# The routing stage of an attention and mixture-of-experts kernel, rewritten for exactly 16 pairs of batches

## The chip, the cores and the metric

The kernel runs on one core of a Trainium2 chip. The metric is the device time of one execution in microseconds (us); lower is better. PE is TensorE (matmuls), DVE is VectorE, ACT is ScalarE, POOL is GpSimd and SP is SyncE, which here only issues DMAs.

## The reference, cut to what matters

```python
x = x + xattn(ctx, ctx, layernorm(x))        # 32 batches of 256 rows x 256; 77 context rows per batch
h = rms_norm(layernorm(x)) * norm_w
rw, sel = top_k(softmax(h @ Wg.T), 2)        # each row goes to 2 of 8 experts
# rows are sorted by (batch, expert); in each such segment a gated slot attention runs over the rows in order,
# with q = swish(h @ Wq.T) shared, and k, v, f from the expert's own weights
out = sum over the two experts of rw * o     # then rms_norm, @ Wo.T
x = x + out
```

## The kernel before, in words

The kernel has three stages. The **routing stage** does the cross attention, both norms, the query projection, the choice of two experts, and computes for every row the place in a sorted table `rows_d` in HBM to which it is scattered (once for each of its two experts). A short **table** stage then works out which expert each block of 128 sorted rows belongs to. The **chunk stage** runs the slot attention over 135 blocks of 128 rows, and a last stage sums the two experts' results and projects them. The change touches the routing stage alone.

The routing stage works on a pair of batches at a time: 16 pairs (`NG`), each of 4 tiles of 128 rows (`TG`). Each engine runs its own function `pair(i, u)`, whose order is written out by hand, and one turn of it holds different steps of several pairs. `at(k)` gives the pair `m = i - k` that a step works on and the buffer `w` of two that it uses. A helper `turns` runs the first six turns as straight code, turns 6 to 15 as a hardware loop of two turns, and the remaining ones as straight code. In the loop, waits and addresses are computed in registers. Semaphores connect the engines: a step waits for a count and raises one.

What one pair does, in the order of the data:

- SP (`load`) brings x twice, as `XS` (two buffers, L274) and as the resident `X1` (L278), and the context `CTX` (L283). ACT starts three DMAs of 2 MB each for the expert weights `W` in its turns 0 to 2 (L894).
- PE transposes `XS`, multiplies context and folded weights (`KQ`, L611 and L614), gets scores (L636, L652), values (`VO`, L644) and the attention result (L660, L664). DVE takes the statistics of `X1` (L1105, L1200), POOL makes the inverse root `RS1 = VE1 ** -0.5` (L381, L383), and DVE scales the scores with it (`SS`, L1221).
- DVE adds the result into `X1` (L1095) and takes statistics again (L1132, L1176); POOL makes `CO2` and `MB2` from them (L432 to L439); ACT writes the normed row into `ROW` (L887), which has two slots. The wait of L887 is for the scatter of the pair that used the slot before.
- PE transposes `ROW` (rank and `qg` follow: L570 to L572, L588, L594), ACT forms the swish pieces, DVE the routing masks (`MASK`, L1209, L1213), the positions (`POSK`, L1230) and the indices `IDX` (L1250). PE's rank product of a pair needs `MACC`, a running count that POOL adds up (L389, L425).
- POOL scatters the pair with 8 indirect DMAs, each of 128 rows of 516 floats (L420), one after another behind a wait for `IDX`. It also multiplies one sixteenth of `W` by the norm weights per turn (L400).

After the last pair PE makes one product for the final counts (L678), DVE fills the tables, SP writes padding rows, and SP's first load of sorted rows (`X`, L317) waits for all of it and for all scatters.

Of the kernel before, what the change touches and what calls it, by code (L numbers as in the profile page):

```python
# [11 lines left out]
P = 128  # L12
# [42 lines left out]
def hold(eng, sem):  # L55

    eng.sem_inc(sem, 1)
# [13 lines left out]

def xattn_gsa_moe(nc, x, ctxT, wk, wq, wv, woT, bqc, bvc, bo, nwc, wqgT, wfkvT, gwc, fwoT, out):
    with ExitStack() as ctx:
# [5 lines left out]
        def sem(*names):  # L79
# [18 lines left out]
        mhalf = sb("mhalf", [P, TG])  # L98
# [43 lines left out]
        MV1 = sb("MV1", [P, 2, TG, 2])  # L142
# [10 lines left out]
        MV2 = sb("MV2", [P, 2, TG, 2])  # L153
        VE2 = sb("VE2", [P, TG])
        NM2 = sb("NM2", [P, TG])
        CO2 = sb("CO2", [P, 2, TG])
        MB2 = sb("MB2", [P, 2, TG])
        ROW = sb("ROW", [P, 2, TG, RW])
# [66 lines left out]
        sem("d_w0", "d_w1", "d_w2", "d_W", "d_x0", "d_x1", "d_xs0", "d_xs1", "d_c0", "d_c1", "d_pad", "d_scat0", "d_scat1", "d_padw",  # L225
            "d_row0", "d_row1", "d_o0", "d_o1", "d_oc0", "d_oc1", "d_oc2", "d_oc3",
            "d_out0", "d_out1", "d_out2", "d_out3")
        sem("iota", "cmem", "csel", "cumT", "halves", "foldq", "foldw", "foldg", "m_ps", "m1", "m2", "wb", "cb")
        sem("m1c", "vo_cb", "kq_ps", "kq", "vo_ps", "vo", "bn1", "stat1", "ve1", "rstd1", "xnT_ps", "xnT", "s_ps", "soft",
            "p", "sump", "ri", "pT_ps", "pT", "attn_ps", "x1", "bn2", "stat2", "ve2", "comb", "y", "yT_ps", "yT", "qg_ps",  # L230
            "lg", "siga", "sigb", "lsq", "rowq", "route", "d21", "cbcn", "ce", "macc", "rank_ps", "idx", "base", "turn")
# [9 lines left out]
        def phase_a_over(eng):  # L241

            for name, per in (("rank_ps", 1), ("attn_ps", 2), ("qg_ps", 2), ("s_ps", 2), ("pT_ps", 1), ("xnT", 2), ("yT", 2),
                              ("pT", 1), ("siga", 4), ("sigb", 4), ("idx", 1), ("rowq", 2), ("ri", 1), ("cbcn", 1),
                              ("ce", 1), ("d21", 1)):
                eng.wait_ge(S[name], per * NG)
            eng.wait_ge(S["base"], 1)
            eng.wait_ge(S["macc"], 2 * NG)
            eng.wait_ge(S["comb"], 2 * NG)
            for u in range(2):  # L250
                eng.wait_ge(S[f"d_scat{u}"], 64 * NG)
# [3 lines left out]
        def _(sp):  # L255
# [7 lines left out]
            before, before2 = sp.alloc_register("before"), sp.alloc_register("before2")  # L263

            def load(m, u):

                if isinstance(m, int):
                    nb, nx = m - 1, 2 * m - 2
                else:
                    sp.reg_add(before, m, -1)  # L270
                    sp.reg_mul(before2, before, 2)
                    nb, nx = before, before2
                wait(sp, S["xnT_ps"], nx)
                sp.dma_start(XS[:, u].rearrange("p (b t) d -> p b (t d)", b=2),  # L274
                             x[bass.ds(m * 2 * T, 2 * T), :].rearrange("(b p t) d -> p b (t d)", b=2, t=TPB))\
                    .then_inc(S[f"d_xs{u}"], 16)
                for x2 in range(2):
                    sp.dma_start(X1[:, bass.ds(m * TG + x2 * TPB, TPB), :],  # L278
                                 x[bass.ds(m * 2 * T + x2 * T, T), :].rearrange("(p t) d -> p t d", t=TPB))\
                        .then_inc(S[f"d_x{u}"], 16)  # L280
                wait(sp, S["kq_ps"], nb)
                wait(sp, S["vo_ps"], nb)
                sp.dma_start(CTX[:, u], ctxT[bass.ds(m * P, P), :].rearrange("p (k b n) -> p k b n", k=KT, b=2))\  # L283
                    .then_inc(S[f"d_c{u}"], 16)

            load(0, 0)
            load(1, 1)
            sp.dma_start(gcol[:, :], gwc).then_inc(S["d_w2"], 16)
            sp.dma_start(GW[:, :, :], fwoT.rearrange("(k p) n -> p k n", p=P)).then_inc(S["d_w2"], 16)
            turns(sp, 2, 4, NG, NG, load)  # L290
# [47 lines left out]
        def _(g):  # L338
# [8 lines left out]
            g.wait_ge(S["cmem"], 6)  # L347
# [20 lines left out]
            g.wait_ge(S["cmem"], 7)  # L368
            g.memset(PADR[:, CU_:CU_ + 1], 0.0).then_inc(S["zero"], 1)

            def pair(i, u):

                def at(k):
                    return i - k, (u + k) % 2, within(i, k, NG + k)

                m, w, on = at(0)
                if on:
                    wait(g, S["soft"], 3 * m - 5)
                    wait(g, S["stat1"], m + 1)
                    hold(g, S["turn"])  # L380
                    g.tensor_scalar(VE1[:, :], MV1[:, w, :, 1], 1.0, EPS, ALU.mult, ALU.add).then_inc(S["ve1"], 1)  # L381
                    wait(g, S["ve1"], m + 1)
                    g.tensor_tensor(RS1[:, w, :], VE1[:, :], mhalf[:, :], ALU.pow).then_inc(S["rstd1"], 1)  # L383
                m, w, on = at(3)
                if on:
                    wait(g, S["macc"], 2 * m)
                    wait(g, S["rank_ps"], m - 1)
                    wait(g, S["route"], 15 * m + 13)
                    g.tensor_tensor(MACC[:, w, 1, :], MACC[:, w, 0, :], MASK[:, 0, 1, :], ALU.add).then_inc(S["macc"], 1)  # L389
                m, w, on = at(2)  # L390
                if on:
                    wait(g, S[f"d_scat{w}"], 64 * (m - w))
                    hold(g, S["turn"])
                    g.tensor_copy(ROW[:, w, :, CB_:CN_ + 1], BNT[:, bass.ds(m * TG, TG), :]).then_inc(S["cbcn"], 1)
                m, w, on = at(3)
                if on:
                    wait(g, S["d_W"], 48)
                    wp = W[:, w, bass.ds((m - w) * (WPC // 2), WPC)]
                    hold(g, S["turn"])
                    g.tensor_tensor(wp, wp, vtmp[:, 2, w:w + 1].broadcast_to([P, WPC]), ALU.mult).then_inc(S["foldw"], 1)  # L400
                m, w, on = at(3)
                if on:
                    wait(g, S["route"], 15 * m + 4)
                    hold(g, S["turn"])
                    g.tensor_scalar(ROW[:, w, :, CE_], KEY[:, 0, :], -1.0, float(E), ALU.mult, ALU.add)\
                        .then_inc(S["ce"], 1)
                    wait(g, S["route"], 15 * m + 7)
                    g.tensor_tensor(D21[:, bass.ds(m * TG, TG)], M2v[:, :], M1v[:, :], ALU.subtract)\
                        .then_inc(S["d21"], 1)
                    wait(g, S["cbcn"], m + 1)  # L410
                    wait(g, S["ce"], m + 1)
                    wait(g, S["idx"], m + 1)
                    for x2 in range(2):
                        wait(g, S["y"], 2 * m + 1 + x2)
                        wait(g, S["rowq"], 2 * m + 1 + x2)
                        hold(g, S["turn"])
                        for k in range(2):
                            for t in range(TPB):
                                j = x2 * TPB + t
                                g.indirect_dma_start(rows_d, bass.IndirectOffsetOnAxis(  # L420
                                    ap=IDX[:, w, k * TG + j:k * TG + j + 1], axis=0), ROW[:, w, j, :], None)\
                                    .then_inc(S[f"d_scat{w}"], 16)
                    wait(g, S["macc"], 2 * m + 1)
                    wait(g, S["rank_ps"], m)
                    g.tensor_tensor(MACC[:, 1 - w, 0, :], MACC[:, w, 1, :], MASK[:, 1, 1, :], ALU.add)\  # L425
                        .then_inc(S["macc"], 1)
                m, w, on = at(1)
                if on:
                    wait(g, S["y"], 2 * m - 2)
                    wait(g, S["stat2"], m + 1)  # L430
                    hold(g, S["turn"])
                    g.tensor_scalar(VE2[:, :], MV2[:, w, :, 1], 1.0 + EPS, EPS * EPS, ALU.mult, ALU.add)\  # L432
                        .then_inc(S["ve2"], 1)
                    g.tensor_scalar(NM2[:, :], MV2[:, w, :, 0], -1.0, 0.0, ALU.mult, ALU.add)\
                        .then_inc(S["ve2"], 1)
                    wait(g, S["ve2"], 2 * m + 2)
                    g.tensor_tensor(CO2[:, w, :], VE2[:, :], mhalf[:, :], ALU.pow).then_inc(S["comb"], 1)
                    wait(g, S["comb"], 2 * m + 1)
                    g.tensor_tensor(MB2[:, w, :], NM2[:, :], CO2[:, w, :], ALU.mult).then_inc(S["comb"], 1)  # L439

            turns(g, 0, 6, NG, NG + 3, pair)
# [94 lines left out]
        def _(pe):  # L536
# [22 lines left out]
            def pair(i, u):  # L559

                def at(k):
                    return i - k, (u + k) % 2, within(i, k, NG + k)
# [925 lines left out]
```

## Time and profile before

| | us |
|---|---|
| median of 3 runs | 1762.31 (1759.89 to 1767.55) |
| the profiled execution, its own time | 1757.14 |
| its span, first to last instruction | 1755.0 |
| routing stage, first matmul of pair 0 to first sorted-row load | 17 to 366 |
| chunk stage and what follows | 366 to 1755 |

The profiled execution's time is its span and 2.1 us around it. All rows below are from that execution; their times count from the start of the span.

### The profile page before, as it was taken

To read this page: it belongs to the slowest core of one execution; us is meant where nothing else is said; L and a number is where in the kernel's file an instruction comes from. 1 tells how busy PE (TensorE), PEld (TensorE's weight loads), DVE (VectorE), ACT (ScalarE), POOL (GpSimd) and SP (SyncE) were. 2 spreads that over 40 slices of the span, in tenths; PEclk is the share of its full clock that TensorE was granted. 3 is DMA by queue.
4 is the path that set the end of the run, shared out by engine and by line. 5 is a ranking of instruction groups with operands and counts; after the bars stand their busy time and mean duration, and the time that the engine had idled before them with its cause. 6 is when DMAs were issued, how large, how long until landed. Compare 5 with 4: busy or idle time off the path is not lost.

```text
span 1755.0 us, 45886 instructions
## 1 busy us (share of the span) xinstructions
PE 1621.4 (92%) x11915; PEld 1334.6 (76%) x11916; DVE 1234.3 (70%) x3456; ACT 1035.2 (59%) x2542; POOL 863.5 (49%) x2029
## 2 busy tenths in 40 slices
PE   7788987259999999999999999999999999999698
PEld 6677765138888888888888888888888888888576
DVE  4566666337777777777777777777777777777587
ACT  2565655136666666666666666666666666666354
POOL 2476767515444444454454454454454444544333
PEclk9898988579999999999999999999999999999899
DMA  8454553221111111111111111111111111111187
GB/s 299 137 200 171 192 198 135 114 73 47 36 45 45 36 45 43 38 45 41 40 45 38 44 45 36 45 45 36 45 45 36 45 45 36 45 36 45 55 286 255
DMA packets 66754, 144.31 MB, mean 82 GB/s; under 512 B 9920, under 2 KB 13632, under 8 KB 65952
## 3 DMA queue, kind: packets, MB, share of 16 engines
q1 hardware_dynamic: 44576, 77.71, 15.2%
q0 software_dynamic: 16720, 51.53, 7.7%
q10 hardware_dynamic: 5424, 14.68, 2.2%
q8 instruction: 14, 0.23, 0.1%
q14 instruction: 20, 0.16, 0.0%
HBM read 79.75 MB, written 64.13 MB: 82 GB/s over the span
## 4 chain that ended last, share of the span: by engine, by line
PE 82%; POOL 5%; issue 5%; DVE 4%; DMA 2%; ACT 1%; SPq 1%; DVEq 0%; ACTq 0%; POOLq 0%
PE ps L809 14%; PE ps L538 13%; PE ps L760 8%; PE ps L779 6%; PE ps L800 6%; PE ps L744 5%; PE ps L797 5%; PE ps L735 4%; PE ps L776 4%; PE ps L786 4%; POOL rows_d L420 4%; PE ps L752 3%; PE ps L788 3%; PE ps L588 2%; PE ps L836 2%
## 5 line engine op out<-in xcount | busy, mean ns | idle before, releaser
L809 PE MATMUL ps<-W,XT 128*128 x540 | 263.3, 610 | 1.0 <-ACT XT L974 0.9
L466 POOL TENSOR_TENSOR FAC<-EF 128x2 f32<-128x2 f32 x135 | 26.8, 198 | 407.9 <-ACT EF L982 407.9
L490 POOL DMA_INDIRECT exp_d<-OV,IDO x135 | 147.5, 1093 | 103.7 <-issue 90.0
L968 ACT ACTIVATE SG<-LS 128x256 f32<-128x256 f32 x135 | 56.3, 417 | 200.8 <-DVE LS L1398 200.8
L1381 DVE SCALAR_TENSOR_TENSOR ST<-SP_,CONT,ps 64x256 f32<-64x256 f32 x270 | 129.4, 479 | 52.6 <-PE ps L735 48.2
L420 POOL DMA_INDIRECT rows_d<-ROW,IDX x128 | 125.3, 979 | 73.6 <-issue 73.6
L760 PE MATMUL ps<-W,XT 128*128 x540 | 153.3, 407 | 0.0
L800 PE MATMUL ps<-KV,TM 128*128 128x64 f32 x1080 | 151.2, 263 | 0.0
L779 PE MATMUL ps<-SIN,AM 128*128 128x64 f32 x1080 | 150.4, 262 | 0.0
L996 ACT ACTIVATE SP_<-ST,FAC 128x256 f32<-128x256 f32 x270 | 122.4, 500 | 37.1 <-PE ps L800 36.8
L809 PEld LDWEIGHTS ps<-W,XT 128*128 128x128 f32 x540 | 92.9, 192 | 66.5 <-issue 66.5
L800 PEld LDWEIGHTS ps<-KV,TM 128*128 128x128 f32 x1080 | 143.3, 193 | 0.0
L779 PEld LDWEIGHTS ps<-SIN,AM 128*128 128x128 f32 x1080 | 142.4, 192 | 0.0
L1363 DVE COPY QVGT<-ps 128x256 f32<-128x256 f32 x135 | 57.3, 425 | 112.7 <-PE ps L538 112.6
L1005 ACT ACTIVATE AB<-ps 128x512 f32<-128x512 f32 x135 | 80.6, 597 | 84.3 <-PE ps L809 84.3
L980 ACT ACTIVATE EN<-ps 128x256 f32<-128x256 f32 x135 | 51.9, 384 | 123.2 <-PE ps L788 123.2
L797 PE MATMUL ps<-SP_,QVM 128*128 128x128 f32 x540 | 123.2, 310 | 0.9 <-issue 0.9
L776 PE MATMUL ps<-HK,QTM 128*128 128x128 f32 x540 | 112.0, 289 | 2.2 <-POOL QTM L506 1.2
L760 PEld LDWEIGHTS ps<-W,XT 128*128 128x128 f32 x540 | 92.2, 190 | 23.8 <-issue 0.6
L974 ACT ACTIVATE XT<-ps 128x512 f32<-128x512 f32 x135 | 78.2, 579 | 46.2 <-PE ps L538 45.4
L538 PE MATMUL ps<-ident,X 128*128 128x128 f32 x540 | 81.6, 274 | 24.9 <-DMA X<-rows_d 24.8
L1341 DVE TENSOR_TENSOR OV<-ps,RIN 128x256 f32<-128x256 f32 x135 | 57.3, 425 | 64.6 <-PE ps L800 64.5
(227 smaller groups left out, 4556.6 us busy)
## 6 DMA issues: line engine op xcount, KB each, us to landing
X<-rows_d SPq DMA_DIRECT2D x135, 258.0 KB, 2.6
W<-exp_d SPq DMA_DIRECT2D x64, 256.0 KB, 4.1
XS<-in_x SPq DMA_DIRECT2D x16, 512.0 KB, 4.8
X<-in_x SPq DMA_DIRECT2D x32, 256.0 KB, 4.6
out<-W ACTq DMA_DIRECT2D x32, 256.0 KB, 4.6
W<-in_wfkvT ACTq DMA_DIRECT2D x3, 2048.0 KB, 9.0
rows_d<-PADR SPq DMA_DIRECT2D x16, 258.0 KB, 2.5
CTX<-in_ctxT SPq DMA_DIRECT2D x16, 154.0 KB, 2.6
```

The source lines that it names most:

```text
L420: g.indirect_dma_start(rows_d, bass.IndirectOffsetOnAxis(ap=IDX[:, w, k * TG + j:k * TG + j + 1], axis=0), ROW[:, w, j, :], None)\
L490: g.indirect_dma_start(exp_d, bass.IndirectOffsetOnAxis(ap=IDO[:, w, :], axis=0), OV[:, w, :], None).then_inc(S[f"d_o{w}"], 16)
L538: tr = lambda o, i, n=P: nc.tensor.transpose(o, i, ident[0:n, 0:n])
L744: last = mm(ps[:, 4 + b, pr * P:(pr + 1) * P], KST[HD * b:HD * b + HD, w, 2 + pr, :], QVGT[HD * b:HD * b + HD, w, pr, :], start=True, stop ...
L760: last = mm(ps[:, 7, 0:D], XT[:, w, k, :], W[:, k, bass.ds(e * (3 * D) + 2 * D, D)], start=(k == 0), stop=(k == KT - 1))
L776: mm(ps[:, 1, pr * P:(pr + 1) * P], QTM[:, w, pr, :], HK[:, w, pr, :], start=True, stop=True)
L779: last = mm(ps[:, 1, h * HD:(h + 1) * HD], AM[:, w, h, :], SIN[:, w, h * HD:(h + 1) * HD], start=False, stop=True, skip_group_check=True)
L797: mm(ps[:, 2, pr * P:(pr + 1) * P], QVM[:, w, pr, :], SP_[:, w, pr, 1, :, :], start=True, stop=True)
L800: last = mm(ps[:, 2, h * HD:(h + 1) * HD], TM[:, w, h, :], KV[:, w, 1, h, :], start=False, stop=True, skip_group_check=True)
L809: last = mm(ps[:, 6, :], XT[:, w, k, :], W[:, k, bass.ds(e * (3 * D), 2 * D)], start=(k == 0), stop=(k == KT - 1))
L996: last = A(SP_[:, w, pr], ST[:, pr], ACT.Copy, scale=FAC[:, w, pr:pr + 1])
L1381: V.scalar_tensor_tensor(out=ST[q, :, :, h, :].rearrange("p a k d -> p (a k) d"), in0=SP_[q, w, :, :, h, :].rearrange("p a k d -> p (a k) ...
```

## The change

The routing stage is written as straight code for 16 pairs, turns 0 to 20, without the hardware loop and without registers in waits and addresses. The steps of a pair are spread over more turns (a pair's last four scatters are now five turns after its first step, before three), and the order of steps within a turn is new on PE, ACT, DVE and POOL.

- `XS` is gone: PE's transposes read `X1`, and x is loaded once. `CTX` and `ROW` have three slots in place of two.
- POOL's two inverse roots with their four helper operations are gone. ACT forms them as `exp(-0.5 * ln(var + eps))`: four operations on 128x4 values per pair; DVE forms `MB2`.
- The scatters of a pair are split: tiles 2 and 3 in turn m+4, tiles 0 and 1 in turn m+5, ahead of the next pair's tiles 2 and 3.
- `MACC` is added up in one go, ahead of the scatters.
- `W` is loaded by SP in 8 pieces, each behind the loads of an odd pair, in place of three DMAs of 2 MB from ACT.
- Some PSUM banks serve other steps, and some semaphores are merged or split.

The core of the diff; the order of PE, ACT and DVE is in the words above and in the prediction:

```diff
-        XS = sb("XS", [P, 2, TG, D])
-        CTX = sb("CTX", [P, 2, KT, 2, K])
+        CTX = sb("CTX", [P, 3, KT, 2, K])
-        ROW = sb("ROW", [P, 2, TG, RW])
+        ROW = sb("ROW", [P, 3, TG, RW])
...
+                if m % 2:
+                    e = m // 2
+                    wait(sp, S["foldw"], 2 * e - 2)
+                    sp.dma_start(W[:, :, e * WPC:(e + 1) * WPC], wfkvT[:, :, e * WPC:(e + 1) * WPC])\
+                        .then_inc(S[f"d_W{e % 2}"], 16)
...
# POOL, the whole turn after
+            def pair(i):
+                m, on = i - 2, 2 <= i < NG + 2
+                if on:
+                    wait(g, S[f"d_W{m // 2 % 2}"], 16 * (m // 4 + 1))
+                    wp = W[:, m % 2, (m // 2) * WPC:(m // 2 + 1) * WPC]
+                    g.tensor_tensor(wp, wp, vtmp[:, 2, m % 2:m % 2 + 1].broadcast_to([P, WPC]), ALU.mult)\
+                        .then_inc(S["foldw"], 1)
+                m, on = i - 3, 3 <= i < NG + 3
+                if on:
+                    wait(g, S[f"d_scat{m % 3}"], 128 * (m // 3))
+                    g.tensor_copy(ROW[:, m % 3, :, CB_:CN_ + 1], BNT[:, m * TG:(m + 1) * TG, :])\
+                        .then_inc(S["cbcn"], 1)
+                m, on = i - 4, 4 <= i < NG + 4
+                if on:
+                    wait(g, S["routex"], 10 * m + 10)
+                    g.tensor_tensor(MACC[:, m % 2, 1, :], MACC[:, m % 2, 0, :], MASK[:, 0, 1, :], ALU.add)\
+                        .then_inc(S["macc"], 1)
+                    g.tensor_tensor(D21[:, m * TG:(m + 1) * TG], M2v[:, :], M1v[:, :], ALU.subtract)\
+                        .then_inc(S["d21"], 1)
+                    wait(g, S["macc"], 2 * m + 1)
+                    g.tensor_tensor(MACC[:, 1 - m % 2, 0, :], MACC[:, m % 2, 1, :], MASK[:, 1, 1, :], ALU.add)\
+                        .then_inc(S["macc"], 1)
+                m, on = i - 5, 5 <= i < NG + 5
+                if on:
+                    wait(g, S["rowq"], 2 * m + 2)
...
+                m, on = i - 4, 4 <= i < NG + 4
+                if on:
+                    wait(g, S["slot"], 3 * m + 3)
+                    wait(g, S["rowq"], 2 * m + 1)
+                    wait(g, S["cbcn"], m + 1)
+                    wait(g, S["ce"], m + 1)
...
# ACT: the inverse roots
+                    wait(act, S["stat2"], m + 1)
+                    A(VE2[:, :], MV2[:, :, 1], ACT.Ln, bias=epsc[:, 1:2], scale=1.0 + EPS)\
+                        .then_inc(S["comb"], 1)
...
+                    A(CO2[:, m % 2, :], VE2[:, :], ACT.Exp, scale=-0.5).then_inc(S["comb"], 1)
+                    A(RS1[:, m % 2, :], VE1[:, :], ACT.Exp, scale=-0.5).then_inc(S["rstd1x"], 1)
...
+                    A(VE1[:, :], MV1[:, :, 1], ACT.Ln, bias=epsc[:, 0:1]).then_inc(S["rstd1"], 1)
# ACT: a slot of ROW is written when the scatter of the pair three before has landed
+                    wait(act, S[f"d_scat{m % 3}"], 128 * (m // 3))
+                    for j in (2, 3):
+                        last = A(ROW[:, m % 3, j, 0:D], X1[:, m * TG + j, :], ACT.Identity,
+                                 bias=MB2[:, m % 2, j:j + 1], scale=CO2[:, m % 2, j:j + 1])
```

The steps that follow the `rowq` and `ce` waits on POOL are four indirect DMAs each, as before. PE's turn after holds, by pair: values (i-3), first scores (i-2), the transpose of the probabilities (i-3), second scores (i-2), x transpose (i-1), attention (i-3), `ROW` transpose (i-4), attention (i-3), `ROW` transpose and first `qg` (i-4), rank (i-5), second `qg` (i-4), x transpose (i-1), `KQ` (i).

## Rows read from the trace of the kernel before

**Rows 1.** The page's first line.
```profile
span 1755.0 us, 45886 instructions
```
**Rows 2.** Stretches: length, busy us of each engine (instructions), granted clock, DMA.
```profile
17.20:48.56 31.36, 28.07 (x174) 24.59 (x173) 17.72 (x67) 13.09 (x27) 5.37 (x11) 0.95 0.86 312
48.56:62.06 13.50, 13.50 (x88) 12.03 (x87) 11.72 (x48) 10.90 (x23) 4.92 (x11) 1.00 0.30 92
62.20:333.24 271.04, 212.17 (x1115) 178.67 (x1113) 161.96 (x654) 150.17 (x304) 189.66 (x290) 0.84 0.47 170
365.84:1660.00 1294.16, 1281.42 (x10125) 1051.92 (x10125) 955.71 (x2435) 814.20 (x2026) 619.17 (x1620) 0.99 0.14 41
```
**Rows 3.** POOL in order of time: start, us, what; idle before it.
```profile
62.20 1.27 POOL L420 DMA_INDIRECT rows_d<-ROW,IDX  x1 [3.99 <-issue]
...
201.49 0.19 POOL L432 TENSOR_SCALAR VE<-MV 128x4 f32<-128x4 f32 x1
...
204.71 0.20 POOL L389 TENSOR_TENSOR MACC<-MACC,MASK 128x8 f32<-128x8 f32 x1
...
205.00 1.46 POOL L400 TENSOR_TENSOR W<-W,vtmp 128x768 f32 x1
...
208.64 1.11 POOL L420 DMA_INDIRECT rows_d<-ROW,IDX  x1 [1.61 <-issue]
...
218.62 0.21 POOL L425 TENSOR_TENSOR MACC<-MACC,MASK 128x8 f32<-128x8 f32 x1
...
264.27 1.10 POOL L420 DMA_INDIRECT rows_d<-ROW,IDX  x1 [1.61 <-issue]
...
281.70 1.11 POOL L420 DMA_INDIRECT rows_d<-ROW,IDX  x1 [1.61 <-issue]
...
333.24 1.03 POOL L420 DMA_INDIRECT rows_d<-ROW,IDX  x1 [1.23 <-issue]
```
**Rows 4.** DVE in order of time: the indices of the same pair.
```profile
207.43 0.16 DVE L1250 CAST IDX<-IDF 128x8 int32<-128x8 f32 x1
```
**Rows 5.** PE in order of time: start, us, what; idle before it.
```profile
48.56 1.22 PE L611 MATMUL ps<-CTX,M 128*128 128x154 f32 x8
...
62.06 1.22 PE L611 MATMUL ps<-CTX,M 128*128 128x154 f32 x8
...
96.85 0.63 PE L538 MATMUL ps<-ident,ROW 128*128 128x128 f32 x4 [1.12 <-ACT ROW L887]
...
99.04 3.52 PE L588 MATMUL ps<-WQG,YT 128*128 128x264 f32 x8
...
204.72 0.66 PE L538 MATMUL ps<-ident,ROW 128*128 128x128 f32 x4 [0.29 <-ACT ROW L887]
...
207.12 1.95 PE L588 MATMUL ps<-WQG,YT 128*128 128x264 f32 x8
```
**Rows 6.** ACT in order of time: a row write that waited for its slot.
```profile
222.50 2.08 ACT L887 ACTIVATE ROW<-X,MB,CO 128x256 f32 x4 [4.83 <-DMA rows_d<-ROW,IDX]
```
**Rows 7.** Waits of the stretch 62.2 to 333.24: total us, times, longest us.
```profile
ACT ROW L887 <- DMA rows_d<-ROW,IDX: 27.1, 7, 9.1
```
**Rows 8.** Groups of the whole span on ACT: count, busy us, mean ns.
```profile
L982 ACT ACTIVATE EF<-ps 128x4 f32<-128x4 f32 x135 | 22.7, 168 | 0.0
```
**Rows 9.** POOL in the chunk stage, in order of time.
```profile
907.54 1.09 POOL L490 DMA_INDIRECT exp_d<-OV,IDO  x1 [0.65 <-issue]
```
**Rows 10.** POOL in the last straight turns, in order of time.
```profile
319.83 0.97 POOL L420 DMA_INDIRECT rows_d<-ROW,IDX  x1 [2.10 <-issue]
```
**Rows 11.** PE's last product of the routing stage, and SP's first load of sorted rows.
```profile
343.41 0.60 PE L678 MATMUL ps<-MACC,ones 128*128 128x8 f32 x2 [11.86 <-POOL MACC L425]
...
365.84 1.47 SPq L317 DMA_DIRECT2D X<-rows_d  x2
```
**Rows 12.** DMA issues of the routing stage: count, KB each, median us to landing.
```profile
XS<-in_x SPq DMA_DIRECT2D x16, 512.0 KB, 4.8
W<-in_wfkvT ACTq DMA_DIRECT2D x3, 2048.0 KB, 9.0
```

More of the change, by code:

```diff
@@ L241, in phase_a_over @@
         def phase_a_over(eng):
[L243 to L246, printed above, removed]
+            for name, count in PAIR_ENDS:
+                eng.wait_ge(S[name], count * NG)
             eng.wait_ge(S["base"], 1)
[L248 to L251, printed above, removed]
+            for u in range(3):
+                eng.wait_ge(S[f"d_scat{u}"], 128 * len(range(u, NG, 3)))
         @block.sync
@@ L288, in _ @@
+            for m in range(NG):
+                load(m)
             sp.dma_start(gcol[:, :], gwc).then_inc(S["d_w2"], 16)
             sp.dma_start(GW[:, :, :], fwoT.rearrange("(k p) n -> p k n", p=P)).then_inc(S["d_w2"], 16)
-            turns(sp, 2, 4, NG, NG, load)
             sp.wait_ge(S["zero"], 3)
@@ L367, in _ @@
             g.wait_ge(S["zero"], 2)
-            g.wait_ge(S["cmem"], 7)
+            g.wait_ge(S["cmem"], 9)
             g.memset(PADR[:, CU_:CU_ + 1], 0.0).then_inc(S["zero"], 1)
[L371 to L376, printed above, removed]
+            def pair(i):
+                m, on = i - 2, 2 <= i < NG + 2
                 if on:
[L378 to L384, printed above, removed]
-                if on:
[L386 to L390, printed above, removed]
-                if on:
[L392 to L395, printed above, removed]
-                if on:
[L397 to L401, printed above, removed]
-                if on:
[L403 to L409, printed above, removed]
@@ new lines, in pair @@
+                m, on = i - 5, 5 <= i < NG + 5
+                if on:
+                    wait(g, S["rowq"], 2 * m + 2)
+                    for k in range(2):
+                        for j in (0, 1):
+                            g.indirect_dma_start(rows_d, bass.IndirectOffsetOnAxis(
+                                ap=IDX[:, m % 2, k * TG + j:k * TG + j + 1], axis=0), ROW[:, m % 3, j, :], None)\
+                                .then_inc(S[f"d_scat{m % 3}"], 16)
+                m, on = i - 4, 4 <= i < NG + 4
@@ L441, in _ @@
-            turns(g, 0, 6, NG, NG + 3, pair)
+                    hold(g, S["turn"])
+                    for k in range(2):
+                        for j in (2, 3):
+                            g.indirect_dma_start(rows_d, bass.IndirectOffsetOnAxis(
+                                ap=IDX[:, m % 2, k * TG + j:k * TG + j + 1], axis=0), ROW[:, m % 3, j, :], None)\
+                                .then_inc(S[f"d_scat{m % 3}"], 16)
+                m, on = i - 3, 3 <= i < NG + 3
+                if on:
+                    wait(g, S["routex"], 10 * m + 1)
+                    g.tensor_scalar(ROW[:, m % 3, :, CE_], KEY[:, 0, :], -1.0, float(E), ALU.mult, ALU.add)\
+                        .then_inc(S["ce"], 1)
@@ L443, in chunk @@
+            for i in range(NG + 5):
+                pair(i)
             def chunk(c, u):
@@ L676, in _ @@
+            for i in range(NG + 5):
+                pair(i)
             pe.wait_ge(S["macc"], 2 * NG)
-            pe.wait_ge(S["route"], 15 * NG)
-            mm(ps[:, 5, 0:E], ones[:, :], MACC[:, 0, 0, :], start=True, stop=True).then_inc(S["base"], 1)
+            pe.wait_ge(S["slot"], 3 * NG)
+            mm(ps[:, 3, 0:E], ones[:, :], MACC[:, 0, 0, :], start=True, stop=True).then_inc(S["base"], 1)
             pe.wait_ge(S["tables"], 1)
             pe.wait_ge(S["csel"], 4)
-            pe.wait_ge(S["cumT"], 1)
@@ L884, in normed @@
                     hold(act, S["turn"])
[L885 to L888 removed]
+                    for j in (2, 3):
+                        last = A(ROW[:, m % 3, j, 0:D], X1[:, m * TG + j, :], ACT.Identity,
+                                 bias=MB2[:, m % 2, j:j + 1], scale=CO2[:, m % 2, j:j + 1])
@@ L889, in normed @@
                     last.then_inc(S["y"], 1)
-                four = lambda ap: ap.rearrange("p (t k n) -> p t k n", t=TPB, k=KT)
-                if isinstance(i, int) and i < 3:
-                    q = i * E * D
-                    act.dma_start(W[:, :, q:q + E * D], wfkvT[:, :, q:q + E * D])\
-                        .then_inc(S["d_W"], 16)
-                m, w, on = at(0)
+                    wait(act, S[f"d_scat{m % 3}"], 128 * (m // 3))
+                    for j in (0, 1):
+                        last = A(ROW[:, m % 3, j, 0:D], X1[:, m * TG + j, :], ACT.Identity,
+                                 bias=MB2[:, m % 2, j:j + 1], scale=CO2[:, m % 2, j:j + 1])
@@ L953, in pair @@
                     wait(act, S["qg_ps"], 2 * m + 2)
-                    A(LG[:, TPB:TG, :], ps[:, 0:2, D:D + E], ACT.Copy).then_inc(S["lg"], 1)
-                    ln1p(m, 0, "a")
-            turns(act, 0, 6, NG, NG + 3, pair)
+                    A(LG[:, 0:TPB, :], ps[:, 4:6, D:D + E], ACT.Copy).then_inc(S["lg"], 1)
+            for i in range(NG + 5):
+                pair(i)
             def chunk(c, u):
@@ L1133, in pair @@
-                m, w, on = at(3)
-                if on:
-                    wait(dve, S["d21"], m)
-                    wait(dve, S["lg"], 2 * m + 2)
-                    V.tensor_reduce(M1v[:, :], lg, AX, ALU.max).then_inc(S["route"], 1)
-                m, w, on = at(0)
+                    wait(dve, S["bn1"], 2 * m + 2)
+                    wait(dve, S["rstd1"], m)
+                    hold(dve, S["turn"])
+                    for j in range(TG):
+                        last = V.bn_aggr(MV1[:, j, :], BN1[:, j, :])
@@ new lines, in pair @@
+                    last.then_inc(S["stat1"], 1)
+                m, on = i - 4, 4 <= i < NG + 4
+                if on:
+                    wait(dve, S["routex"], 10 * m + 6)
+                    V.tensor_reduce(KEY[:, 1, :], EQ1[:, :, :], AX, ALU.max).then_inc(S["routex"], 1)
+                m, on = i - 1, 1 <= i < NG + 1
+                if on:
+                    wait(dve, S["s_ps"], 2 * m + 2)
+                    wait(dve, S["rstd1x"], m + 1)
+                    for j in range(TG):
+                        last = V.scalar_tensor_tensor(out=SS[:, j, :], in0=ps[:, 6, j * K:(j + 1) * K], scalar=RS1[:, m % 2, j:j + 1],
+                                                      in1=KQ[:, m % 2, 2, j // TPB, :], op0=ALU.mult, op1=ALU.add)
+                    last.then_inc(S["soft"], 1)
@@ L1254, in step @@
+            for i in range(NG + 5):
+                pair(i)
             def step(ins):
```

717 lines of the change are left out of this document (338 added, 379 removed).

## The prediction

> **What bounds the kernel now.** I read the page first, for the span of 1755.0 us [rows 1]; its profiled execution took 1757.14. Shares of busy time over the whole span say little here, because three quarters of it is another stage. So the second view is the busy times by stretch [rows 2]. From 365.84 on PE is busy 1281 of 1294 us at the full clock: that stage is PE's, and no line of it changes. From 62.20 to 333.24, in the routing stage, no engine is full: POOL 190 of 271 us, PE 212 at a mean granted clock of 0.84. These 271 us are 15 periods between the first and the sixteenth group of scatters [rows 3], so a pair costs 18.07 us.
>
> The third view is POOL in order of time [rows 3], which shows what a period is made of. In the shortest periods, 264.27 to 281.70, a pair takes 17.43 us and POOL waits once, 1.61 us, for the indices. Eight indirect DMAs run from 208.64 to 218.62, 9.98 us; from 201.49 to 204.71, 3.22 us, POOL makes the two inverse roots. The scores wait for the second root, the indices for the scores that stand ahead of them on DVE, and POOL's next scatters for the indices: `IDX` ends at 207.59 [rows 4] and the DMA starts 1.05 us later. So POOL's own work and DVE's answer to it form the loop. In longer periods ACT waits for a slot of `ROW` until a scatter has landed: 27.1 us in 7 times [rows 7]; at 222.50 it starts 3.9 us after the last issue has ended [rows 6, 3].
>
> What the stage could do is seen in one turn, 48.56 to 62.06 [rows 2, 5]: every step of four pairs but the scatters, in 13.50 us, PE busy throughout at clock 1.00 (2.4 GHz), DVE 11.7, ACT 10.9.
>
> **The change part by part.**
>
> *POOL.* A pair loses the stretch of 3.22 us. Its first group of four scatters now belongs to the pair before, whose indices have long been written, so the wait of 1.61 before the first DMA falls to what a DMA behind plain arithmetic shows, 0.65 [rows 9]: 0.96 less. 17.43 - 3.22 - 0.96 = 13.25; with 0.1 for the second `MACC`, which waits for the first, POOL needs 13.4 us. The second group waits for `IDX` of its own pair; it stands behind about 5 us of other scatters, and if the indices are later than these, it costs up to 1.05 us. I take 0.
>
> *PE.* The products are the same; a transpose of `X1` is as large as one of `XS`. So PE needs 13.5 us per pair at the full clock [rows 2], and PE and POOL meet within 0.1 us. DVE gains one operation of 128x4 in place of none, about 0.2 us on 11.7. ACT gains four on 128x4 at 0.168 each [rows 8], 0.7 on 10.9, and waits in its order between them: below 13.5 both. The roots leave the loop: the scores' root is formed a turn ahead of them.
>
> *Slots of `ROW`.* The second half of a pair's scatter is issued in POOL's turn m+5 and the slot written in ACT's turn m+6. Behind that half POOL has four DMAs (5.0), the `CE_` operation, the multiplication of `W` (1.46 [rows 3]) and a copy, about 7.0 us, until the next `MACC`; ACT comes to the slot some 2.8 us ahead of that `MACC` (two updates of `X1`, mask operations and a row write lie between). So 4.2 us are left for a landing that took 3.9. I take 0; with a landing of 5.5 us, ACT comes 1.3 us late and PE's `ROW` transposes, the next in its queue, about 1 us late.
>
> *DMAs.* 16 loads of `XS` go, and three of 2 MB from ACT [rows 12] become eight on SP's queue, each behind the loads of an odd pair and a wait for POOL's multiplication of an earlier piece. Behind that wait stands the next pair's x, needed two turns later, so it costs nothing; without that cover, 4.8 us once per late load [rows 12]. Up to 48.56 the DMA share was 0.86 [rows 2], so the filling may gain: 0 to 5 us, I take 0.
>
> *Straight code.* The six straight turns with scatters before show two gaps that no wait of the code explains: 2.10 before 319.83 where 0.30 is usual [rows 10], and 3.99 before 62.20 where about 1.7 would be explained by the indices. That is 2 us in 2 of 6 turns, 0.7 per turn. I take this for every turn; the ends are 0 and, if each engine had its own gap in every turn, 8. The Trainium skill (Runtime: NRT & Kernel Launch, Instruction fetch mechanics) has straight code streamed with the crossing of a block mostly hidden, and taken branches as what stalls. By it the 0.7 would be 0 and the time 9 us less; the row of 2.10 us lies in straight code, so I keep it.
>
> *A pair, then:* 13.5 + 0.7 + 0.3 for the idle that even a good turn shows at the `ROW` transpose [rows 5] = 14.5 us.
>
> *Filling.* By the orders, the first scatters come in PE's turn 5 in place of turn 4, but turns 0 to 3 hold less: `KQ` alone, then with x transposes, scores, attention. With PE's pieces of the 13.5 (`KQ` 1.7, x 0.9, scores 1.8, values to attention 4.0, `ROW` and `qg` 4.4, rank 0.7) turns 0 to 4 sum to 30 us, 32 with `KQ` of turn 0 at the lower clock (1.2 GHz); with 2 for waits turn 5 starts at 17 + 34 = 51, and its indices are 12 us into it. First scatters at 63, against 62.2.
>
> *Ending.* Pair 12 comes 12 x 14.5 = 174 later, at 237; pair 13 after 13.4, pairs 14 and 15 after 11.9 each, since `W` is done: 274. The last indices come about 4 earlier (they need the `MACC` that stands in front of the two groups): 270. The final product no longer waits for POOL's last DMAs, only for the indices and `MACC`. From it to the first load of sorted rows it was 365.84 - 343.41 = 22.4 us [rows 11], so the chunk stage starts at 292.4. The last scatter (274 + 10.6 + 3.9 = 288.5) has landed by then; were it later, each us would count.
>
> 365.84 - 292.4 = 73.4 us saved: 1757.1 - 73.4 = 1683.7. The median stood 5.2 us above the profiled execution, so 1689. One us per pair is worth 12 to 13 us.
>
> **The rivals.**
>
> *PE's clock falls each turn.* At 96.85 PE had idled 1.12 us, and its next `qg` block took 3.52 us against 1.95 in the turn at 204.72 with an idle of 0.29 [rows 5]. If the waits of a turn come in one piece of that size, a pair costs 13.5 + 1.1 + 1.6, with 0.3 for slower transposes 16.5 us: 2 x 13 = 26 us more, 1715. For it speaks that PE and POOL are equally long and that PE waits for POOL at one place, the rank. Against it, that the rank stands behind some 9 of the turn's 13.5 us of matmuls and needs only the masks and two additions. The Trainium skill (TensorE: Matmul & The Clock Gate, A second HAM failure mode: psum-queue depth-cycling) says that cycling through PSUM banks leaves short idles between groups of matmuls, and that the clock then swings; all eight banks are reused within a turn here. By that rule it is this case and 1715; the trace agrees in turns such as that at 96.85 and disagrees in those at 48.56 and 204.72.
>
> *No change: the slot still holds.* If scatters land as late as in the worst wait (9.1 us, [rows 7]) in every turn, ACT comes 9.1 - 4.2 = 4.9 us late and PE cools behind it: 14.5 + 4.9 + 0.6 = 20 us, about 1760. Against it: less is loaded, and the case read above took 3.9.
>
> *Slower: gaps in straight code.* If the 2 us gap comes on every engine in every turn at different places, all of them on PE's path, a pair costs 13.5 + 8 = 21.5, 7 more than forecast: 91 us, 1780. It decides from about 20.8 us per pair, that is 7 us of gaps. Against it: the turn 48.56 to 62.06 was straight code and had none on PE.
>
> **How the numbers follow.** Engines meet, 13.5 to 15.5 us per pair, 1677 to 1702: 0.70. The clock falls, up to 17 us, 1702 to 1722: 0.21. Slot: 0.05. Gaps: 0.04. The prediction is 1689. Below 1677 lies only a faster filling, 5 us: 1672. The range 1672 to 1722 takes in the first two cases and leaves about 1 in 10 out. Half a per cent, 9 us, is about what a measurement of this kernel can tell from no change. Faster 0.92, same 0.04, slower 0.04.
>
> **What would show it.** Right: scatter groups 14 to 15 us apart; POOL's periods without idle of more than 0.7 in front of the first group; PE's mean clock near 1.00 from turn 5 on; the first load of sorted rows at about 292; the chunk stage of the same length as before. Wrong: ACT's `ROW` waiting for scatters every turn; `qg` blocks of 3 us; gaps put down to issue in the middle of a group; the second group waiting for `IDX`; or a chunk stage that has become longer.

## The result and the profile after

The changed kernel takes 1673.88 us (1670.58 to 1673.98, 4 runs) against 1763.38 for the kernel before beside it: ratio 0.9487, 95% interval 0.9463 to 0.9511. 1689 was predicted, in a range of 1672 to 1722. The profiled execution took 1673.87.

The busy times by stretch of the changed kernel, as in [rows 2]: length, busy us of PE, PEld, DVE, ACT and POOL (instructions), granted clock, DMA share, GB/s.

```profile
span 1671.8 us, 44572 instructions
...
17.91:48.44 30.53, 30.52 (x205) 28.31 (x206) 22.94 (x89) 17.51 (x41) 0.89 (x3) 0.94 0.27 89
48.44:193.10 144.66, 144.66 (x947) 129.44 (x946) 132.93 (x540) 123.59 (x286) 106.22 (x146) 1.00 0.67 231
193.10:258.48 65.38, 46.91 (x229) 38.10 (x229) 39.83 (x159) 40.07 (x90) 45.47 (x65) 0.82 0.47 179
282.32:1580.00 1297.68, 1280.76 (x10125) 1050.32 (x10125) 955.74 (x2435) 814.34 (x2026) 619.54 (x1620) 0.99 0.14 41
```

From 48.44 to 193.10 lie eleven turns, most of them of 13.15 us, in which PE is never idle, at clock 1.00; in [rows 2] it was 212 of 271 us at 0.84. That makes PE the engine that sets the period; no_fold tests it. PE's product of the final counts (the base product) and SP's first load of sorted rows:

```profile
258.48 0.56 PE L662 MATMUL ps<-MACC,ones 128*128 128x8 f32 x2 [0.86 <-DVE IDX L1226]
```
```profile
282.32 15.20 SPq L316 DMA_DIRECT2D X<-rows_d  x3
```

The first load starts at 282.32 against 365.84 before, 83.5 us earlier, and the span is 83.2 shorter: what follows is as long as it was.

POOL in order of time in one turn of the changed kernel answers to [rows 3]:

```profile
152.74 0.96 POOL L400 DMA_INDIRECT rows_d<-ROW,IDX  x1 [0.30 <-DVE IDX L1226]
154.00 0.96 POOL L412 DMA_INDIRECT rows_d<-ROW,IDX  x1 [0.30 <-issue]
...
157.80 0.96 POOL L412 DMA_INDIRECT rows_d<-ROW,IDX  x1 [0.30 <-issue]
158.83 0.20 POOL L418 TENSOR_SCALAR ROW<-KEY 128x4 f32<-128x4 f32 x1
159.11 1.47 POOL L378 TENSOR_TENSOR W<-W,vtmp 128x768 f32<-128x768 f32 x1
160.52 0.19 POOL L383 COPY ROW<-BNT 128x8 f32<-128x8 f32 x1
161.57 0.36 POOL L388 TENSOR_TENSOR MACC<-MACC,MASK 128x8 f32<-128x8 f32 x1 [0.86 <-DVE MASK L1161]
...
162.41 1.06 POOL L400 DMA_INDIRECT rows_d<-ROW,IDX  x1 [0.16 <-issue]
...
175.29 1.06 POOL L400 DMA_INDIRECT rows_d<-ROW,IDX  x1 [0.16 <-DVE ROW L1171]
```

From 162.41 to 175.29 POOL works without a wait, 12.88 us. That is less than PE needs, so in other turns it waits 0.86 for `MASK`. The second group (L412) follows the first after the usual 0.30: the indices are there.

In turn 16, the first without a new pair, the pattern breaks. ACT, PE, POOL and SP there:

```profile
199.45 1.09 ACT L893 ACTIVATE ROW<-X,MB,CO 128x256 f32<-128x256 f32 x2 [2.33 <-DMA rows_d<-ROW,IDX]
```
```profile
200.59 1.11 PE L519 MATMUL ps<-ident,ROW 128*128 128x128 f32 x4 [1.95 <-ACT ROW L893]
...
204.06 3.40 PE L614 MATMUL ps<-WQG,YT 128*128 128x264 f32 x8
```
```profile
211.52 0.96 POOL L412 DMA_INDIRECT rows_d<-ROW,IDX  x1 [4.93 <-DVE IDX L1226]
```
```profile
184.26 7.12 SPq L292 DMA_DIRECT2D rows_d<-PADR  x8
```

The slot of `ROW` is late once, by 2.33 us. PE idles 1.95 us for it, its granted clock is 0.50 from 200.5 to 204.0 and 0.57 in the `qg` block behind, which takes 3.40 us in place of 1.95, and POOL's second group waits 4.93 us for its indices. Some 15 us earlier SP had begun to issue all eight padding stores (2.1 MB). The DMA share from 184 to 199 is 1.02, so the DMA engines are full.

### The profile page after: what moved, and what is told of

Its sections match the earlier page's. It is cut to its first block, busy times and chain, and to the rows that moved or that the text cites. A ratio compares the mean times of both kernels' runs of the same rounds, so it can differ in the third digit from the quotient of the medians.

```text
span 1671.8 us, 44572 instructions
## 1 busy us (share of the span) xinstructions
PE 1589.0 (95%) x11915; PEld 1313.4 (79%) x11916; DVE 1239.2 (74%) x3472; ACT 1042.2 (62%) x2606; POOL 820.1 (49%) x1935
## 4 chain that ended last, share of the span: by engine, by line
PE 88%; DVE 3%; issue 3%; DMA 2%; POOL 2%; SPq 1%; ACT 1%; DVEq 0%; ACTq 0%; POOLq 0%
PE ps L792 14%; PE ps L519 14%; PE ps L743 8%; PE ps L762 6%; PE ps L783 6%; PE ps L727 5%; PE ps L780 5%; PE ps L718 5%; PE ps L759 4%; PE ps L769 4%; PE ps L735 3%; PE ps L771 3%; PE ps L614 2%; PE ps L633 1%; PE ps L819 1%
## 5 line engine op out<-in xcount | busy, mean ns | idle before, releaser
L447 POOL TENSOR_TENSOR FAC<-EF 128x2 f32<-128x2 f32 x135 | 26.8, 199 | 407.0 <-ACT EF L960 407.0
L519 PE MATMUL ps<-ident,X 128*128 128x128 f32 x668 | 101.4, 275 | 26.8 <-DMA X<-rows_d 26.8
L519 PEld LDWEIGHTS ps<-ident,X 128*128 128x128 f32 x668 | 83.9, 144 | 43.0 <-DMA X<-rows_d 26.0
L1371 DVE TENSOR_TENSOR AM<-ps,MSK 128x512 f32<-128x512 f32 x135 | 93.4, 692 | 11.9
```

Of the source, the lines that this page charges most:

```text
L519: tr = lambda o, i, n=P: nc.tensor.transpose(o, i, ident[0:n, 0:n])
L1371: V.tensor_tensor(AM[:, w].rearrange("p (a b) n -> p b a n", b=2), ps[:, 0:2, 0:256].rearrange("p b (a n) -> p b a n", a=2), MSK[:, w].uns ...
```

## The experiments

Each kernel was timed beside runs of the kernel before on the same chip.

| kernel | built on | median us | ratio to before (95%) |
|---|---|---|---|
| no_fold | after | 1669.61 | 0.9469 (0.9454 to 0.9485) |
| pow_back | after | 1696.04 | 0.9620 (0.9604 to 0.9637) |
| unsplit | after | 1746.55 | 0.9911 (0.9894 to 0.9928) |
| two_slots | after | 1865.16 | 1.0589 (1.0571 to 1.0607) |
| xs_back | after | 1671.77 | 0.9496 (0.9480 to 0.9511) |
| w_act | after | 1673.74 | 0.9503 (0.9488 to 0.9519) |
| roots_only | before | 1762.79 | 1.0004 (0.9990 to 1.0018) |
| straight | before | 1765.77 | 1.0011 (0.9997 to 1.0024) |
| straight3 | before | 1745.92 | 0.9897 (0.9882 to 0.9912) |
| straight3_roots | before | 1715.09 | 0.9728 (0.9713 to 0.9742) |
| pads_spread | after | 1668.44 | 0.9468 (0.9454 to 0.9482) |
| pads_count | after | 1665.14 | 0.9446 (0.9433 to 0.9458) |

**Who sets the period: no_fold.**

```diff
-  g.tensor_tensor(wp, wp, vtmp[...].broadcast_to([P, WPC]), ALU.mult)
+  g.tensor_tensor(wp[:, 0:8], wp[:, 0:8], vtmp[...].broadcast_to([P, 8]), ALU.mult)
```

> The changed kernel with POOL's multiplication of W cut from 768 columns to 8, so most of W is left without the norm weights (that part of the computation is left out). It takes about 1.4 us out of POOL's 12.85 us of work per pair and nothing else. Theory that PE sets the period after the change (13.15 us per turn, PE never idle from 48.4 to 193.1): the turns stay at 13.15 and the time stays within 4 us of 1674. Rival that POOL is the bound, or equal with PE: 1.3 us per pair go, 16 us in all, about 1657. The DVE operations on MASK that took 1.43 and 0.93 us where they lay beside POOL's work, against 0.18 and 0.16 elsewhere, should all be short if POOL's long operation is what stretches them.

With 1.4 us less on POOL, PE's turns stay at 13.15 us:

```profile
61.16 1.89 PE L546 MATMUL ps<-M,CTX 128*77 128x256 f32 x8
...
74.31 1.89 PE L546 MATMUL ps<-M,CTX 128*77 128x256 f32 x8
```

PE is the bound. Of the 4 us that went, the profiled execution shows most in the draining turns (16 to 20, without a new pair), where PE waits for POOL: the base product moved by 3.4, from 258.48 to 255.09, and 0.6 of that was there at the start of turn 16.

**The roots back on POOL: pow_back.** The four operations, as POOL had them, stand between its two groups of scatters; ACT's four go.

> The changed kernel with the two inverse roots back on POOL (four operations between its two groups of scatters) and gone from ACT; the new order, three slots and all else stay. Theory that POOL at 12.85 us stands just under PE's 13.15 and that the roots' 3.2 us would make it the bound: 16.0 to 16.4 us per pair, PE idle 3 us a turn and cooling in some, 1674 + 12.5 x 3 = 1711 to 1722. Rival that the new order alone is what counts and the roots lie in slack: 1674 to 1680.

A pair cost 15.27 us on POOL (rank products at 86.42, 101.67, 116.96), not 16.0: the roots' stretch is 2.4 us here. PE waited 1.87 for `MACC` every second turn and its clock fell behind it, to 0.55 from 117.70 to 121.40. Two of its rows show that (the same `qg` block at 102.36, at clock 1.00, took 2.03):

```profile
116.96 0.41 PE L637 MATMUL ps<-MACC,ones 128*128 128x32 f32 x2 [1.87 <-POOL MACC L388]
...
117.70 3.65 PE L648 MATMUL ps<-WQG,YT 128*128 128x264 f32 x8
```

22 us in all: the mechanism was right, the forecast 15 to 26 us too large.

**The split: unsplit.**

```diff
-  # turn m+5, ahead of the wait for the next pair's indices: tiles 0 and 1 of pair m
-  wait(g, S["rowq"], 2 * m + 2)
-  for k in range(2):
-      for j in (0, 1): g.indirect_dma_start(...)
   # turn m+4, behind the wait for the indices of pair m
-      for j in (2, 3): g.indirect_dma_start(...)
+      for j in (2, 3, 0, 1): g.indirect_dma_start(...)
```

> The changed kernel with all eight scatters of a pair in the turn m+4, behind the wait for its own indices; nothing is issued between MACC and the indices any more. Theory: the loop MACC, rank, positions, IDX (4.4 us from the start of MACC to the end of IDX in the turn at 161.57), 1.05 to the first DMA, 10.1 of scatters and 2.1 of other work must run one after another: 17.6 us per pair, 1674 + 12.5 x 4.5 = 1730, up to 1750 if PE's clock falls with it. Rival that POOL's length alone counts: 13.2 to 13.5 per pair, 1674 to 1680.

1746.55: 73 of the 90 us are gone. POOL shows the loop, with nothing to issue while DVE and PE make the indices:

```profile
128.43 0.20 POOL L393 TENSOR_TENSOR MACC<-MACC,MASK 128x8 f32<-128x8 f32 x1
133.95 1.06 POOL L404 DMA_INDIRECT rows_d<-ROW,IDX  x1 [5.32 <-DVE IDX L1218]
```

From 116.21 to 206.62 five pairs took 18.1 us each, a little over the 17.6 expected, with PE's clock at 0.87 from 73 to 240.

**Two slots: two_slots.** `ROW` with `m % 2`, the waits on the scatter of pair m-2, POOL's copy into `ROW` behind the second group.

> The changed kernel with two slots of ROW in place of three; POOL's copy into ROW moves behind its second group of scatters, since the slot is free only then. Theory: with the split over two turns a slot is free only when the first group of a turn has landed. In the turn at 157.49 ROW is written 4.1 us ahead of MACC; with two slots it waits for MACC, 0.8 to the first DMA, 4.9 for four DMAs and 3.9 of landing, and the next MACC comes 17.2 us behind the row write: 17.2 + 9.6 = 26.8 us per pair, 1674 + 13 x 13.7 = 1850, slower than before. Rival that the slot never held the order and two do as well: 1674 to 1690.

1865.16, 5.9% slower than the kernel before. ACT's row writes are 27.3 to 27.5 us apart (26.8 expected), each behind a landing:

```profile
103.99 1.09 ACT L895 ACTIVATE ROW<-X,MB,CO 128x256 f32<-128x256 f32 x2 [11.38 <-DMA rows_d<-ROW,IDX]
...
131.45 1.09 ACT L895 ACTIVATE ROW<-X,MB,CO 128x256 f32<-128x256 f32 x2 [11.49 <-DMA rows_d<-ROW,IDX]
```

**The loads: xs_back and w_act.** The first loads x twice, the second brings `W` by ACT's three DMAs of 2 MB.

> The changed kernel with x of pairs 0 to 13 loaded once more (512 KB each, ahead of the pair's own loads on SP's queue) into the place of the last pair's x, which nobody reads before it is loaded itself; each such load waits for the one before. Theory that x loaded twice was off the path once PE's transposes read X1: 1674, at most 3 us more, since x of pair 0 comes some 2 us later behind its copy. Rival that the DMA traffic sets when scatters land (DMA share 0.67 from 48.4 to 193.1, and 2.1 MB at 184 cost a stumble): ROW waits for scatters in the middle of the stage too, 1685 or more.

> The changed kernel with W loaded by three DMAs of 2 MB that ACT issues in its turns 0 to 2, as before the change. Theory that 6 MB in one go lie ahead of x and context of pairs 1 to 4 on the same DMA engines (6 MB at the 312 GB/s of the filling before are 20 us) and PE, which is busy 30.52 of the first 30.53 us after the change, then has to wait: turn 5 starts 3 to 10 us later, 1677 to 1684; the turns after it carry less traffic and stay at 13.15. Rival that W's place in the queues is worth nothing: 1674 within 2.

xs_back changed nothing: PE stays at 13.15 us with a DMA share of 0.79 in place of 0.70 (60 to 193). In w_act PE did wait in the filling, once and for context:

```profile
37.09 2.42 PE L646 MATMUL ps<-CTX,M 128*128 128x154 f32 x8 [2.97 <-DMA CTX<-in_ctxT]
```

Its clock there was 0.83 in place of 0.94, and the turns of the middle came 5.6 us later (`VO` products at 54.04 for 48.44). So the late turn 5 that I expected came, and the longer time did not, as the rival had it: turn 16 took 12.8 us in place of 16.9, with a wait of 1.03 for `ROW` in place of 1.95, and the base product came at 259.10, only 0.6 later. `W` in eight pieces buys 5.6 us at the start, and the same amount goes again in the draining turns. That the last piece of `W` in front of the padding stores is the reason was not tried.

**The roots alone, in the kernel before: roots_only.**

```diff
-  # POOL: VE1, RS1 = VE1 ** -0.5; VE2, NM2, CO2 = VE2 ** -0.5, MB2
+  # ACT, ahead of the row write
+  A(VE2[:, :], MV2[:, w, :, 1], ACT.Ln, bias=epsc[:, 1:2], scale=1.0 + EPS)
+  A(CO2[:, w, :], VE2[:, :], ACT.Exp, scale=-0.5)
...
+  A(VE1[:, :], MV1[:, w, :, 1], ACT.Ln, bias=epsc[:, 0:1])
+  A(RS1[:, w, :], VE1[:, :], ACT.Exp, scale=-0.5)
+  # DVE: MB2 = -mean * CO2
```

> The kernel before, with its hardware loop, its two slots and its order, with one change: the two inverse roots are formed on ACT (logarithm and exponential) and MB2 on DVE. Theory that the roots were in POOL's loop and that the wait for the indices goes with them: POOL 14.2 to 15.0 us per pair, with the waits for a slot of ROW (27.1 us over the stage before) still there, 1.7 per pair: 15.5 to 16.7, 1757 - 15 x 2 = 1715 to 1735. So about half of the gain. Rival that order, slots and split are everything: 1750 to 1762. Rival that the roots are everything: 1680 to 1690.

Nothing, and my expectation fell. ACT's row writes and POOL's first DMA show why:

```profile
191.21 2.08 ACT L870 ACTIVATE ROW<-X,MB,CO 128x256 f32 x4 [0.62 <-DMA rows_d<-ROW,IDX]
...
227.31 2.08 ACT L870 ACTIVATE ROW<-X,MB,CO 128x256 f32 x4 [1.68 <-DMA rows_d<-ROW,IDX]
```
```profile
214.41 1.07 POOL L415 DMA_INDIRECT rows_d<-ROW,IDX  x1 [3.18 <-issue]
...
226.05 0.20 POOL L384 TENSOR_TENSOR MACC<-MACC,MASK 128x8 f32<-128x8 f32 x1 [1.49 <-DVE MASK L1219]
227.29 0.19 POOL L389 COPY ROW<-BNT 128x8 f32 x1 [1.04 <-DMA rows_d<-ROW,IDX]
```

The slot written at 191.21 is scattered from 214.41 and free at 227.3: 36.1 us for a slot, two slots, 18.05 us per pair, which is the period of the kernel before. With two slots any two writes of one slot lie two periods apart, so the 36.1 alone proves nothing; it is the period because ACT waits for the landing at both ends, and it does so in front of 11 of the 14 row writes of this stage (29.3 us). What POOL saves it now waits: for `MASK`, for the landing ahead of its copy, and in front of the first DMA.

**Step by step from before: straight, straight3, straight3_roots.** The hardware loop replaced by straight code; then three slots of `ROW` as well (transposes read `X1`, which makes the place); then the roots on ACT as well.

> The kernel before with its hardware loop over turns 6 to 15 replaced by the same turns as straight code with constants in waits and addresses; nothing else is changed. The run with the roots alone on ACT moved nothing, since POOL then waits for MASK, for landing and for the indices: ROW was written at 191.21 and again in the same slot at 227.31, 36.1 us for two pairs, which is the period of 18.05. Theory that this loop over a slot of ROW sets the time before: straight code does nothing for it, 1755 to 1765. Rival that the loop's registers and branches cost part of each turn (idle put down to issue, 0.2 to 0.5 us in front of some operations, about 1 us per pair): 1745.

> As the straight kernel, with three slots of ROW; XS is gone and PE's transposes read X1, which makes the place. Theory: the slot loop falls to 36.1 / 3 = 12 us per pair, the waits of ACT for scatters go, and the next bound is POOL with the roots, its shortest period before, 17.4 us: 15 x 0.65 = 10 us less, 1745 to 1755. Rival that the slot was the whole matter: 13.5 to 15 us per pair, 1700 to 1715.

> As straight3, with the roots on ACT as well: third slot and roots together in the old order, the scatters not split. Theory: what is left is the loop that the unsplit kernel showed, MACC, rank, positions, indices, then eight scatters (in the run with the roots alone 6.3 us from MACC to the first DMA, 9.95 of DMAs, 0.3): 16.5 to 17.5 us per pair, 1757 - 15 x 0.55 to 1.5 = 1735 to 1750. Rival that slot and roots together give the gain and the split is a detail: 14 to 15 us per pair, 1695 to 1710.

Straight code is worth nothing. The third slot gives 18 us (the second load of x is gone there too, which xs_back prices at nothing in the changed kernel). What ACT waited for ahead of `ROW`, in straight and in straight3:

```profile
L890 ACT ACTIVATE ROW<-X,MB,CO x64: 583/586/601, 41.3 to 319.1; 128x256 f32<-128x256 f32 x64
its engine sat idle before it (us, times) until:
  DMA rows_d<-ROW,IDX: 40.1, 11
  POOL MB L440: 9.0, 3
```
```profile
L886 ACT ACTIVATE ROW<-X,MB,CO x64: 583/586/601, 44.0 to 303.4; 128x256 f32<-128x256 f32 x64
its engine sat idle before it (us, times) until:
  issue: 23.0, 12
  POOL MB L436: 9.0, 2
```

The waits for landings are gone, and POOL's first DMAs come 17.14 to 17.15 us apart from 134.63 to 220.35, POOL's length with the roots:

```profile
134.63 1.11 POOL L417 DMA_INDIRECT rows_d<-ROW,IDX  x1 [1.35 <-issue]
...
151.78 1.10 POOL L417 DMA_INDIRECT rows_d<-ROW,IDX  x1 [1.34 <-issue]
```

Now the same roots are worth another 31 us. 1715 lies between the 1735 to 1750 that I expected and the rival's 1695 to 1710: the count is added up every 14.8 us in the best stretch (five pairs from 104.36 to 178.48), since the first DMA stands 3.7 us behind `MACC` there, not the 6.3 that I took from roots_only:

```profile
133.92 0.20 POOL L381 TENSOR_TENSOR MACC<-MACC,MASK 128x8 f32<-128x8 f32 x1 [1.19 <-DVE MASK L1219]
...
137.59 1.06 POOL L412 DMA_INDIRECT rows_d<-ROW,IDX  x1 [1.36 <-issue]
```

**The padding stores: pads_spread, and the last count: pads_count.**

```diff
   for m in range(NG):
       load(m)
+      if 5 <= m < 5 + E:
+          sp.dma_start(rows_d[PADROW + (m - 5) * P:PADROW + (m - 4) * P, :], PADR[:, :])
-  for i in range(E):
-      sp.dma_start(rows_d[PADROW + i * P:PADROW + (i + 1) * P, :], PADR[:, :])
```

> The changed kernel with the eight stores of padding rows issued one behind the loads of each of pairs 5 to 12 instead of all eight at once at 184.26. Theory that these 2.1 MB delayed the landing of the scatters that ROW waited for at 199.45 (2.33 us), after which PE fell to the lower clock for a block: that stumble goes, 4 to 6 us less, 1668 to 1670. Rival that the stumble comes from something else in the draining turns, such as the last loads or the order: no change within 2 us. Second rival: the stores now compete with loads of x and W and delay earlier turns: slower by up to 5.

1668.44, 5.4 us less than the changed kernel. The intervals of the two ratios overlap, so the trace must carry the claim: turn 16 takes 11.58 us (193.01 to 204.59) in place of 16.86 (193.32 to 210.18) and has no late slot, the DMA share from 184 to 199 is 0.68 in place of 1.02, and the turns from 48 to 193 are as long as before.

> The changed kernel with the padding stores spread as in the run before, and MACC of the last pair (and D21) done behind the first of the four DMAs of the group that it stood behind, since MASK of that pair is ready at 247.29 and MACC came at 251.13 there while PE had been idle for 8.76 us. Theory that this chain (MACC, rank, indices, base product, tables, padding rows, first load) ends last and scatters land in time: 3 to 3.6 us less, 1665. Rival that the last scatters' landing ends last then: they come 0.5 us later in this order, 1668.5 or 0.5 more.

1665.14, 3.3 less again by the medians, the fastest version. The base product came at 249.40 in place of 253.71, the first load of sorted rows only 2.7 us earlier, SP in pads_spread and in pads_count:

```profile
265.92 8.52 SPq L299 DMA_DIRECT2D rows_d<-PADR  x8
276.97 1.49 SPq L318 DMA_DIRECT2D X<-rows_d  x2
```
```profile
261.18 10.10 SPq L299 DMA_DIRECT2D rows_d<-PADR  x8
274.29 15.19 SPq L318 DMA_DIRECT2D X<-rows_d  x3
```

The last padding stores now lie beside the last scatters and take 10.10 for 8.52; the last scatter has landed at 272.41. Both ends lie within 2 us, so shortening this chain alone can give little more.

## Why the prediction was right, point by point

**The bound after** was named rightly and its size was 1.35 us too large. PE was put at 13.5 and measured 13.15. The 0.7 for gaps in straight code was wrong in cause: the gap of 2.10 us [rows 10] is there in the changed kernel too, 2.06 in front of 252.04, and in both kernels it stands in front of the 114th indirect DMA:

```profile
252.04 0.98 POOL L412 DMA_INDIRECT rows_d<-ROW,IDX  x1 [2.06 <-issue]
```

So it does in all twelve variants, loop or straight code: 1.92 to 2.14 us in eleven of them, 1.46 in pads_count, where the `MACC` operations stand just ahead. It goes with their count, not with the code; the straight run (1.0011) says the same. The 114th is the second scatter of pair 14 in all of them, so place and count are not told apart. Here the rule of the Trainium skill that was weighed against the row (Runtime: NRT & Kernel Launch, Instruction fetch mechanics: straight code is streamed, the crossing of a block mostly hidden) was the better guide. The 3.99 us before 62.20 were not explained; in the changed kernel the first DMA starts 1.0 us behind its indices. The 0.3 at the `ROW` transposes was 0. Twelve turns by 1.35 are 16 us.

**POOL** was put at 13.4 and took 12.85; the first DMA follows arithmetic after 0.16, not 0.65 [rows 9].

**The filling** was 1.5 us shorter than predicted (first scatters at 61.53, not 63): PE was busy 30.52 of its 30.53 us, so the 2 us for waits were 0.

**The ending** was too short by some 6 us net of these: base product at 258.48, not 270, where 17.5 us less of filling and turns would have made it 252.5. In it lie turn 16's late slot, which was costed at nothing (removed, it gave 5.4), and the 2.06 in front of the 114th DMA, for which the ending had no term. From the base product to the first load it took 23.84, not 22.4. Together: 11.5 earlier, 1.4 later, 10.1 us at the first load, which is 1683.7 against 1673.87. The 5.2 us between the profiled execution and the median before did not come again after. Some of the closeness is luck: gaps of 0.7 in twelve turns, 8 us that did not come, stood in the sum against the 5.4 and 2.1 that it lacked.

**The bound before** was read only in part, and this step failed without showing in the sum. "POOL's own work and DVE's answer to it form the loop" holds for the shortest periods, 17.4 us. Over the stage ACT's row writes waited for a landed scatter in 7 turns (27.1 us, [rows 7]) and for POOL's `MB`, made from the second inverse root, in 7 others:

```profile
ACT ROW L887 <- POOL MB L439: 14.6, 7, 4.2
```

So two loops of nearly one length took turns, that of POOL and that over a slot of `ROW`, and the average of 18.07 is their mix. Taking the roots away alone (roots_only) left the slot's loop at 36.1 us for two slots and made POOL wait instead; taking the slot away alone (straight3) left POOL's at 17.14. The sum came out because the change breaks both loops, and each term of it was an engine's length after both are gone.

**The parts,** as the runs tell them: straight code 0, the third slot 18, then the roots 31, then split and order 41. These depend on the order in which they are taken: without the third slot the roots are worth 0; with all else in place, putting the roots back on POOL costs 22, taking away the split 73, the third slot 191. The x and `W` loads are worth nothing net.

**The rivals.** The clock fell in none of the eleven full turns, 1.00 for 144.66 us, so 16.5 us per pair did not come; PE's groups leave no idle that the trace shows. What the Trainium skill tells of another kernel (TensorE: Matmul & The Clock Gate, A second HAM failure mode: psum-queue depth-cycling), short idles between groups at which the clock swings, did not come here, though all eight banks are reused within a turn. The 1.12 us before 96.85, which the prediction took as agreeing with it, were a wait for ACT's `ROW`. The clock did fall behind idle times of 1.87 to 1.95 us, in pow_back and in turn 16. The slot rival came true once, in turn 16, at 2.33 us.

What stays open is how the last 41 us divide between the split and the order of PE, ACT and DVE. The new order does not bring them alone: without the split it takes 1746.55 (unsplit), 31 us more than the old order without it (straight3_roots, 1715.09). Whether the split pays in the old order is not known, since no run split the scatters there. The third slot of `CTX` and the new PSUM banks were not tried by themselves.

## What to carry to other kernels

List every loop with its period before choosing what to remove, buffers as well as engines: a slot's time from write to free, divided by the number of slots, is a period like any other. Where two loops are within a few per cent (17.4 and 18.05 here), removing the shorter alone is worth nothing, since its waits move to the next place, and removing the longer alone is worth only the distance to the shorter (0 and 18 us of 1763 here); the shorter pays once the longer is gone (another 31). Look at the turns after the steady stage by themselves: transfers that need no certain time, issued in one piece there, and work that stands in front of a count that everything waits for, cost 5.4 and 3.3 us here.

## What was not expected of the hardware

DVE operations of 128x32 on `MASK` took 0.18 us in most turns and up to 1.47 where they lay beside POOL's multiplication of `W`, 1.47 us long. The durations of L1146 (min/median/max in ns), first in the changed kernel, then in no_fold, where that multiplication is short:

```profile
L1146 DVE TENSOR_TENSOR MASK<-SEL x16: 181/191/1474, 54.1 to 251.7; 128x32 f32<-128x32 f32 x16
```
```profile
L1146 DVE TENSOR_TENSOR MASK<-SEL x16: 180/182/210, 53.4 to 248.3; 128x32 f32<-128x32 f32 x16
```

The Trainium skill has this (SBUF — State Buffer, Who interferes with whom): a DVE instruction with two SBUF inputs, as this one, contends with a GpSimd instruction that reads SBUF, and the page calls the port pair that they share an exclusive lock. The trace agrees: one of the long ones runs from 66.99 to 68.46 us, POOL's multiplication from 66.94 to 68.42. It cost the full turns nothing: they take 13.15 us in no_fold too, because DVE is not the bound. The gap of about 2 us in front of the 114th indirect DMA was not expected either; what makes it was not tried and stays open.
